# Cross-attention and a routed expert layer on one core: six sum slots, sums three blocks late, expert weights from ScalarE's queue

### What does this kernel compute?

```python
x = x + mha(layernorm(x), ctx, ctx)          # 16 heads, causal mask, Wq Wk Wv Wo of 512x512
# expert layer: the position s alone picks one of 8 experts
scores = einsum('sp,tp->st', pe, sign(tile_sigs)); idx = argmax(scores, -1)
y_all = einsum('bsd,tod->bsto', layernorm(x), W) + b
x = x + take_along_axis(y_all, idx4, axis=2)[:, :, 0]
```

### What does the change do?

The sums (y2) and the scatter semaphores get six slots in place of three. Products go through six PSUM banks in place of two, four of them those of the attention scores. The high and low parts of x get three slots in place of two, in memory that the finished row buffers leave. VectorE's loop is reordered: the sum of block j follows the low part of block j + 3, and one transpose stands ahead of the low part. At the seam the expert weights are loaded from ScalarE's DMA queue in place of SyncE's; the first high parts move one tile earlier; GpSimd no longer splits half of expert 1, which VectorE takes; the splits of experts 6, 7 and 3 follow the first low parts. The normalised rows are stored ahead of the biased ones, each with its own semaphore, and SyncE waits for the normalised ones alone.

The same edits in the path for masks that are not causal, which this input doesn't take, are left out below.

```diff
+        X2 = 3
+        x2_hi = sb("x2_hi", [P, X2, DM], F32R)
+        x2_lo = sb("x2_lo", [P, X2, DM], F32R)
+        sb("rest_of_rows", [P, 2 + 2 + 2 * DM])
...
-        def store_rows(sp, rows, batch, half, ring):
-            sp.dma_start(y_rows[rows, :], y_biased[:, ring, :]).then_inc(y_stored[ring], 16)
+        def store_quarters(sp, batch, half, ring):
             dst = x_quarters.rearrange("(i b) s f -> b s i f", i=KC)
             sp.dma_start(dst[batch, half * P:(half + 1) * P] if isinstance(batch, int) else
                          dst[batch, half * P:(half + 1) * P].rearrange("a s i f -> (a s) i f"),
-                         y_normal[:, ring, :].rearrange("p (i f) -> p i f", i=KC)).then_inc(y_stored[ring], 16)
+                         y_normal[:, ring, :].rearrange("p (i f) -> p i f", i=KC)).then_inc(quarters_stored[ring], 16)
+        def store_rows(sp, rows, ring):
+            sp.dma_start(y_rows[rows, :], y_biased[:, ring, :]).then_inc(y_stored[ring], 16)
...
             def store_y(t):
+                sp.wait_ge(y_normal_ready, t + 1)
+                store_quarters(sp, t // 2, t % 2, t % 2)
                 sp.wait_ge(y_biased_ready, t + 1)
-                sp.wait_ge(y_normal_ready, t + 1)
-                store_rows(sp, slice(t * P, (t + 1) * P), t // 2, t % 2, t % 2)
...
-                    if t == h.tiles - 5:
-                        sp.wait_ge(kt_done, h.groups)
-                        sp.wait_ge(q_done, KC * h.groups)
-                        sp.wait_ge(v_done, h.groups)
-                        load_expert_set(sp, FIRST_FREE)
-                    if t == h.tiles - 2:
-                        sp.wait_ge(s_done, h.tiles)
-                        sp.wait_ge(s_drained, h.tiles)
-                        load_expert_set(sp, LATER_FREE)
                 store_y(h.tiles - 2)
                 store_y(h.tiles - 1)
-                load_expert_set(sp, LAST_FREE)
                 for b in range(2):
-                    sp.wait_ge(y_stored[b], 32 * h.tiles // 2)
+                    sp.wait_ge(quarters_stored[b], 16 * h.tiles // 2)
...
-                expert_low(pool, 1, 0, 0)
-                expert_low(pool, 1, 1, 1).then_inc(wf_lo_pool, 1)
...
             def y_normalise(t):
                 y = y_sb[:, t % 2, :]
                 act.wait_ge(y_ready, t + 1)
-                wait(act, y_stored[t % 2], 32 * (t // 2))
+                wait(act, quarters_stored[t % 2], 16 * (t // 2))
...
                     pt_copy(t)
                     if t == 0:
                         exps(1)
+                    if t == h.tiles - 3:
+                        expert_high(act, 0)
                     if t == h.tiles - 2:
-                        expert_high(act, 0)
-                    if t == h.tiles - 1:
                         expert_high(act, 2)
                     if q == 1 and g + 2 < h.groups:
                         ctx_high(g + 2)
                     if q == 2 and g + 2 < h.groups:
                         xt_high(g + 2)
                     ot_high(t)
+                    if t == h.tiles - 3:
+                        expert_high(act, 1)
                     if t + 2 < h.tiles:
                         exps(t + 2)
                     if q == 0 and g + 1 < h.groups:
...
                         q_copy(g + 2, 0)
                     if t >= 2:
                         y_normalise(t - 2)
-                    if t == h.tiles - 2:
-                        expert_high(act, 1)
+                    if t == h.tiles - 5:
+                        act.wait_ge(kt_done, h.groups)
+                        act.wait_ge(q_done, KC * h.groups)
+                        act.wait_ge(v_done, h.groups)
+                        load_expert_set(act, FIRST_FREE)
+                    if t == h.tiles - 3:
+                        act.wait_ge(s_done, h.tiles)
+                        act.wait_ge(s_drained, h.tiles)
+                        load_expert_set(act, LATER_FREE)
                 y_normalise(h.tiles - 2)
                 expert_high(act, 4)
                 y_normalise(h.tiles - 1)
+                act.wait_ge(op_done, h.tiles)
+                load_expert_set(act, LAST_FREE)
                 for t in (5, 6, 7, 3):
...
+                    if t == h.tiles - 2:
+                        expert_low(dve, 1, 0, 1)
+                expert_low(dve, 1, 2, 3)
                 residual(h.tiles - 1)
                 y_moments(h.tiles - 1)
                 dve.wait_ge(y_ready, h.tiles)
-                expert_low(dve, 2).then_inc(wf_lo_dve, 1)
+                dve.wait_ge(wf_lo_pool, 1)
+                expert_low(dve, 2).then_inc(wf_lo_ready, 3)
...
-        y2 = sb("y2", [P, 3, DM])
+        y2 = sb("y2", [P, R, DM])
...
-        scattered = [sem(f"scattered_{r}") for r in range(3)]
+        scattered = [sem(f"scattered_{r}") for r in range(R)]
+        def product_bank(r):
+            return pA[:, r, :] if r < 2 else pS[:, (r - 2) // 2, (r % 2) * 512:(r % 2) * 512 + 512]
...
             def scatter(j):
                 pool.wait_ge(y2_ready, j + 1)
                 pool.indirect_dma_start(out, bass.IndirectOffsetOnAxis(ap=scatter_rows[:, j:j + 1], axis=0),
-                                        y2[:, j % 3, :], None, bounds_check=last_row, oob_is_err=False)\
-                    .then_inc(scattered[j % 3], 16)
+                                        y2[:, j % R, :], None, bounds_check=last_row, oob_is_err=False)\
+                    .then_inc(scattered[j % R], 16)
...
         def experts_scalar(act):
             def high(j):
                 act.wait_ge(x2t_ready, j + 1)
-                wait(act, f_done, j - 1)
-                act.copy(x2_hi[:, j % 2, :], x2t[:, j % 2, :]).then_inc(x2_hi_ready, 1)
+                wait(act, f_done, j + 1 - X2)
...
             def low(j):
                 dve.wait_ge(x2_hi_ready, j + 1)
-                dve.tensor_tensor(x2_lo[:, j % 2, :], x2t[:, j % 2, :], x2_hi[:, j % 2, :].bitcast(F32), ALU.subtract)\
+                dve.tensor_tensor(x2_lo[:, j % X2, :], x2t[:, j % 2, :], x2_hi[:, j % X2, :].bitcast(F32), ALU.subtract)\
                     .then_inc(x2_lo_ready, 1)
             def finish(j):
                 dve.wait_ge(f_done, j + 1)
-                if j >= 3:
-                    dve.wait_ge(scattered[j % 3], 16 * (j // 3))
+                if j >= R:
+                    dve.wait_ge(scattered[j % R], 16 * (j // R))
                 dve.wait_ge(gathered[j % R], 16 * (j // R) + 16)
-                dve.tensor_tensor(y2[:, j % 3, :], pA[:, j % 2, :], yg[:, j % R, :], ALU.add).then_inc(y2_ready, 1)
-            dve.wait_ge(wf_lo_pool, 2)
-            dve.wait_ge(wf_lo_dve, 2)
-            dve.sem_inc(wf_lo_ready, 3)
+                dve.tensor_tensor(y2[:, j % R, :], product_bank(j % R), yg[:, j % R, :], ALU.add).then_inc(y2_ready, 1)
             expert_low(dve, 4)
             expert_low(dve, 5)
             transpose(0)
-            transpose(1)
-            expert_low(dve, 6)
-            low(0)
-            for j in range(NR):
+            for j in range(NR + X2):
                 if j + 1 < NR:
-                    low(j + 1)
-                if j + 2 < NR:
-                    transpose(j + 2)
-                if j == 0:
-                    expert_low(dve, 7)
+                    transpose(j + 1)
+                if j == X2:
                     expert_low(dve, 3).then_inc(wf_lo_ready, NE - 3)
-                finish(j)
+                if j < NR:
+                    low(j)
+                if 1 <= j <= 2:
+                    expert_low(dve, 5 + j)
+                if j >= X2:
+                    finish(j - X2)
...
             def product(k, n, e):
                 j, r = at(k, n)
-                wait(pe, y2_ready, j - 1)
+                wait(pe, y2_ready, j + 1 - R)
                 pe.wait_ge(x2_lo_ready, j + 1)
-                hi, lo = x2_hi[:, r % 2, :], x2_lo[:, r % 2, :]
+                hi, lo = x2_hi[:, r % X2, :], x2_lo[:, r % X2, :]
                 for c in range(KC):
                     for m, (a, part) in enumerate(((hi, 0), (hi, 1), (lo, 0))):
                         o = (part * KC + c) * DM
                         w = wf_hl[:, bass.ds(e, 1), o:o + DM].rearrange("p a n -> p (a n)")
-                        mm = pe.matmul(pA[:, r % 2, :], a[:, c * P:(c + 1) * P], w,
+                        mm = pe.matmul(product_bank(r), a[:, c * P:(c + 1) * P], w,
                                        start=(c == 0 and m == 0), stop=(c == KC - 1 and m == 2))
                 mm.then_inc(f_done, 1)
```

More of the change, by code:

```diff
@@ L176, in kernel_program @@
         late_raw.close()
[L177 to L180, removed]
+        row_stack = ExitStack()
+        y_sb = sb("y", [P, 2, DM + 2], F32, row_stack)
+        y_biased = sb("y_biased", [P, 2, DM], F32, row_stack)
+        y_normal = sb("y_normal", [P, 2, DM], F32, row_stack)
+        sb("rest_of_late_raw", [P, 2 * DM], F32, row_stack)
         attn_stack = ExitStack()
@@ L282, in kernel_program @@
         attn_stack.close()
```

(65 more changed lines are left out.)

1 line of the change is left out of this document (removed).

### What did one profiled run look like?

How to read it: one execution, slowest core, us unless ns; L and a number is a source line. 1 busy time by engine, 2 the same in 40 slices (tenths; PEclk the granted TensorE clock), 3 DMA queues, 4 the chain that set the end, 5 groups by cost and what they waited for, 6 DMA issues and landing times.

```text
span 949.2 us, 16909 instructions
## 1 busy us (share of the span) xinstructions
PE 874.8 (92%) x5416; PEld 697.5 (73%) x5417; DVE 723.4 (76%) x1028; ACT 431.7 (45%) x761; POOL 639.2 (67%) x833
## 2 busy tenths in 40 slices
PE   6999999999999999999999999999727888888896
PEld 4778887887888788788878878887515766767675
DVE  5999878788887888887787888779857656656664
ACT  5545555564555556455555645555461112112121
POOL 4687777586676758767676866764674666666664
PEclk9999999999999999999999999999978999999999
DMA  9513242324324232432424243231886777877772
GB/s 348 175 35 111 79 141 84 124 72 153 104 87 143 82 124 74 151 110 82 144 80 124 78 148 106 86 90 66 291 264 196 241 240 241 243 235 238 247 242 86
DMA packets 123123, 141.59 MB, mean 149 GB/s; under 512 B 16128, under 2 KB 89376, under 8 KB 120992
## 3 DMA queue, kind: packets, MB, share of 16 engines
q1 hardware_dynamic: 111296, 104.69, 35.2%
q0 software_dynamic: 11360, 35.66, 11.5%
q10 hardware_dynamic: 384, 0.21, 0.1%
HBM read 90.18 MB, written 51.90 MB: 150 GB/s over the span
## 4 chain that ended last, share of the span: by engine, by line
PE 71%; DVE 13%; another core or an unknown queue 6%; issue 4%; POOL 2%; DMA 1%; ACT 1%; SPq 1%; DVEq 0%; ACTq 0%; POOLq 0%
PE pS L1429 26%; PE pA L1429 18%; PE pA L1717 7%; PE pS L1487 7%; PE pA L1510 6%; PE pT L1498 5%; DVE y L1674 3%; DVE x2t L1661 2%; DVE x_lo L1666 1%; PE pS L1455 1%; POOL wf_hl L310 1%; DVE s L1281 1%; DVE wf_hl L310 1%; DVE row L1277 1%
## 5 line engine op out<-in xcount | busy, mean ns | idle before, releaser
L1717 PE MATMUL pA<-wf_hl,x_hi 128*128 x560 | 176.5, 397 | 48.3 <-DVE x_lo L1666 45.8
L1717 PEld LDWEIGHTS pA<-wf_hl,x_hi 128*128 128x128 f32 x560 | 104.3, 189 | 78.9 <-issue 58.3
L1272 DVE TENSOR_TENSOR s<-pS,bias 128x1024 f32<-128x1024 f32 x64 | 77.8, 1216 | 82.6 <-PE pS L1487 82.1
L1651 ACT CAST x_hi<-x2t 128x512 fp32r<-128x512 f32 x70 | 43.4, 620 | 183.7 <-remote 88.4
L1632 POOL DMA_INDIRECT out_dram<-y,scatter_rows x70 | 79.2, 1131 | 69.9 <-DVE y L1674 55.4
L1060 POOL TENSOR_TENSOR s<-s,row 128x1024 f32<-128x1024 f32 x64 | 121.7, 1902 | 2.6 <-DVE row L1292 2.6
L1176 ACT CAST ot_hi<-pA 128x512 fp32r<-128x512 f32 x64 | 37.6, 587 | 178.3 <-PE pA L1510 178.3
L1429 PE MATMUL pA<-wo_hi,ot_hi 128*128 128x512 f32 x256 | 108.9, 425 | 5.9 <-DVE ot_lo L1296 5.9
L1036 POOL TENSOR_SCALAR y_mom<-y_mom 128x1 f32<-128x1 f32 x64 | 13.8, 216 | 149.3 <-DVE y_mom L1312 147.9
L1674 DVE TENSOR_TENSOR y<-pA,yg 128x512 f32<-128x512 f32 x70 | 47.6, 680 | 83.3 <-remote 60.4
L1717 PE MATMUL pA<-wf_hl,x_lo 128*128 x280 | 109.7, 392 | 0.0
(11 more groups left out here) (126 smaller groups left out, 1919.0 us busy)
## 6 DMA issues: line engine op xcount, KB each, us to landing
xq<-x_scratch SPq DMA_DIRECT2D x280, 64.0 KB
xt_raw<-in_x_t SPq DMA_DIRECT2D x16, 1024.0 KB, 6.8
x<-in_x SPq DMA_DIRECT2D x64, 256.0 KB, 3.2
y_scratch<-y_biased SPq DMA_DIRECT2D x64, 256.0 KB, 2.1
x_scratch<-y_normal SPq DMA_DIRECT2D x64, 256.0 KB, 2.8
wf_hl<-in_wf SPq DMA_DIRECT2D x8, 1024.0 KB, 9.0
ctx_raw<-in_ctx_t SPq DMA_DIRECT2D x32, 128.0 KB, 2.8
mask_early<-in_mask SPq DMA_DIRECT2D x1, 1536.0 KB, 11.3
```

The source lines that it names most:

```text
L1272: dve.tensor_tensor(h.s_sb[:, t % h.c, :].rearrange("p (h k) -> p h k", h=H), pS[:, 0, :].rearrange("p (h k) -> p h k", h=H), h.bias[:, t ...
L1717: mm = pe.matmul(pA[:, r % 2, :], a[:, c * P:(c + 1) * P], w, start=(c == 0 and m == 0), stop=(c == KC - 1 and m == 2))
```

### How fast was the old version?

| | |
|---|---|
| time, median of 3 runs | 950.22 us (949.5 to 950.38) |
| the profiled execution's own time | 951.01 us, span 949.2 us |
| busy TensorE (PE) | 874.8 us, 92% of the span |
| busy VectorE, ScalarE, GpSimd | 723.4, 431.7, 639.2 us |
| idle ahead of the expert matmuls (high part of x) | 48.3 us, 45.8 of it ended by the low part of x |
| chain that ended last | PE 71%, VectorE 13%, another core or an unknown queue 6% |

### Faster or slower?

The edit cost 1.3% of the run time.

The changed kernel takes 962.84 us (median of 6 runs, 962.12 to 964.27) against 950.6 us for the kernel before on the same chip: 1.0128 of it, 95% interval 1.0114 to 1.0142. It is slower, by about 12 us. The profiled execution took 962.32 us by its own time, its span is 960.5 us (951.01 and 949.2 before).

A forecast was written before the change was run, and what follows sets the result against it. The prediction took the expert stage, from about 717 us, as the bound, its gaps set by sums waiting for scatter slots: 950 - 24 (loop) - 4 (seam) = 922 us, with 909 to 939 us holding it 8 times in 10.

The forecast's parts named there:

- a chain that did not set the pace: Expert stage: low part of x waits on VectorE behind a sum, which waits for a scatter to free its slot.
- A gap of 1.33 us stands behind a sum that waits for the scatter to free one of three slots: Expert stage: TensorE's 1.33 us gap ends with x's low part, behind a sum that waited 3.17 us, read as the scatter.
- With the sum out of the chain TensorE runs three blocks ahead, at 2.90 us a block in place of 3.24: 24 us saved: Expert loop: six scatters, six product banks and three x slots give the head start; estimated 2.90 us a block, 24 us saved.
- the cost of the order (36 us): Expert stage: upper bound on the saving without gaps, 70 x (3.24 - 2.72) = 36 us, not all expected.
- At 2.72 us a block the DMA share would be 0.93, so queues grow and some waits return: Expert stage: DMA engines busy 0.78 at 3.24 us a block, 0.93 at 2.72; the reason for expecting 2.90.
- The seam gives 4 us: Before the first product at 717.06 us: later 2.25 us weight split, relieved GpSimd and normalised-row store save 4 us in all.
- Slower, about 955 us, if the DMA engines limit, gathers come late or ScalarE's loads hold up the last tiles: Slower case: wait moves to gathers, sums return slots later, ScalarE's weight loads delay last tiles' copies; about 955 us, chance 0.03.

### Why was the prediction wrong?

The main cause: the rewritten expert loop, with its three-block head start, carries the whole loss of 12 us. With the expert loop of before put back into the changed kernel (its order, two product banks, two slots for the parts of x at an address 16 bytes on, and the old places of three weight splits), and with the rest of the change left in, it took 952.77 us, 1.0008 of the kernel before (0.9996 to 1.002), in place of 1.0128. The new order attacks a chain that did not set the pace, and it lets TensorE run on into the thing that did.

What did set the pace, in both kernels, goes with the gathers that GpSimd issues. While it issues one gather and one scatter a block, SyncE's sequencer at times spends 0.7 us on a register move that otherwise takes 0.03, and some products are known to be complete only microseconds after their last matmul. Without the 70 gathers the kernel before took 921.75 us (0.968), with no gap between its matmuls and each sum 0.04 us behind the end of its product, and the changed one 925.13 us (0.9713). In the kernel before the delay shows as 21 short and regular stops, mostly of 1.3 to 1.55 us. In the changed one TensorE streams on for longer, its own sequencer falls into slow steps (54 records of 0.64 to 0.76 us in place of 9), and the stops become irregular, up to 2.67 us. These records of TensorE's go with the new loop but do not set its price: with two slots for the parts of x in place of three, which also puts the sums two blocks late in place of three, there were 10, and the kernel took 966.46 us (1.0152).

Step by step:

- *A gap of 1.33 us stands behind a sum that waits for the scatter to free one of three slots.* Wrong. This is the step the rest hung on. In the trace before, the scatter whose slot the sum at 803.75 us needed had landed at about 798.5 us; the sum's product had ended at 801.24 us and was reported as done at 803.73 us. The "remote" releaser was TensorE's own completion, told 2.5 us late. ScalarE shows the same: its next high part needed no scatter and no gather, only that product and x transposed at 800.57 us, and it started within 0.06 us of the sum. From the timeline of the kernel before (the product's last matmul, then the high part):

```profile
800.85 0.39 PE L1717 MATMUL pA<-wf_hl,x_lo 128*128 x1
...
803.80 0.62 ACT L1651 CAST x_hi<-x2t 128x512 fp32r<-128x512 f32 x1 [4.57 <-remote]
```

Six slots in the kernel before, and nothing else, gave 952.23 us (1.0005).
- *With the sum out of the chain TensorE runs three blocks ahead, at 2.90 us a block in place of 3.24: 24 us saved.* The order changed as described: between 740 and 930 us x waits on average 0.7 us from landing to its transpose (7.8 before), and the sum comes 15.3 us after the transpose (8.4 before). But over the stage a block took 3.38 us (236.4 / 70) against 3.22 (225.1 / 70). Summed over the matmuls, the gaps between products shrank by 4.4 us, and 5.6 us of stalls inside products, 4.4 us of half clock and 3.9 us of wider spacing came in. The size of the gapless block was right: 2.72 us was measured in the kernel before without gathers. What I took for the cost of the order (36 us) was nearly all the cost of the late completions: 32.5 us of stops in the kernel before, none without gathers.
- *At 2.72 us a block the DMA share would be 0.93, so queues grow and some waits return.* The share rests on the lower of two windows (0.78 and 0.81), and it was not the reason for anything: in the changed kernel it was 0.71 to 0.79, and with the output rows unwritten it was 0.56 while the time stayed at 963.3 us (1.0134).
- *The seam gives 4 us.* Mis-sized: the first product came 0.2 us sooner. From the last matmul of the attention stage to it there were 20.4 us in place of 21.7 (20.4 to 21.1 in four traces with the whole new seam, 21.7 to 22.9 in three with the old one), so the seam gave 1 to 2 us. The split of weights was out of the way and the last store of normalised rows was issued 0.9 us sooner, but it took 6.09 us to land in place of 2.90; a load of 1 MB of expert weights had just been issued ahead of it from ScalarE's queue. That this load delayed it is argued from the order, which goes with the longer time in every trace; no run changed the order alone. With the old loop back, which takes the later splits out again, and the new loads and stores kept, the kernel was no faster than before.
- *Slower, about 955 us, if the DMA engines limit, gathers come late or ScalarE's loads hold up the last tiles.* The side was the right one, but not the way to it. Gathers landed some 14 us ahead of the sums that used them, the DMA engines had room, and the attention stage's last matmul ended at 695.0 to 697.0 us in the traces with ScalarE's loads against 695.4 to 695.9 with SyncE's. The price was too small as well.

Of the 12 us, some 3 have a separate and small cause. The new parts of x lie at an address from which matmuls follow each other every 234 ns in place of 227; moved by 16 bytes, with nothing else changed, the kernel took 961.91 us (1.0100), and the spacing was 227 again. The rest, some 9 us, appears only together with the gathers: without them the two kernels differ by 3.4 us, about what the spacing is worth.

Two natural explanations of the slower fetches were tried and fell. With two slots for the parts of x in place of three the kernel took 966.46 us (1.0152), so it is not the third slot. With half of the fetches issued by ScalarE, to relieve SyncE, VectorE's waits for fetched x were gone (53.0 us in the changed kernel between 740 and 930 us), and it still took 963.42 us (1.0126), though ScalarE's high parts then came later.

The Trainium skill, "Perfetto Trace Analysis", section "DMA Optimizations", says that spreading DMAs over several issuing engines may help where the making of descriptors is the bottleneck; with half of the fetches moved to ScalarE the ratio of 1.0126 shows no help here.

What stays open: whether it is the issuing of the gathers by GpSimd, or their reads from HBM, that slows the others (the scatters' traffic is ruled out, their issuing is not, and no run left out the issue and kept the reads). Nor was the loop taken apart further: the six product banks and the new order of VectorE's work were not tried one without the other, so which of them costs the 9 us beside the address is not shown; two x slots in place of three did not help.

### What carries over to other kernels?

Before a wait with an unnamed releaser is put down to a ring of buffers, look up when the ring's last user landed and when the producer ended; here both were there in the trace, with a second engine released by the same product at the same time, and would have shown a completion told 2.5 us late. A run that leaves one stream out (here the gathers) says in one step what that stream costs the stage, while a deeper pipeline only lets the fast engine run on into the same limit. An engine with short, regular stops can be better off than one with a head start and a few long stops: here the clock stayed at its higher level through the one and not through the other.

### What did the runs show of the hardware?

- Sequencers slowed together. Where GpSimd had been issuing for over 60% of the last 2 us and TensorE was busy for over 80% of them, SyncE issued the fetches of a block 0.93 us apart on average in the changed kernel and 0.86 us before (80 issues each). They came 0.58 us apart where TensorE was as busy but GpSimd issued for under 30% (14 issues, changed kernel), and 0.54 us where GpSimd issued as much but TensorE was busy for under half (16 issues, kernel before). The slow pace shows only where both come together. GpSimd's own issues changed little: 1.01 us a gather and 1.04 a scatter, against 0.99 and 1.13 before.
- The Trainium skill, "SBUF — State Buffer", section "Who interferes with whom", states of SBUF's ports that the one contention is over those that VectorE and GpSimd share, and that TensorE and ScalarE wait on nobody. What is slowed here is TensorE's sequencer, whose slow records number 54 in the changed kernel and 3 in the same kernel without gathers; no run shows that a port has a part in it, nor which part of the chip links the engines.
- The completion of a product can reach other engines long after its last matmul ends by the profile: 2.5 us in the kernel before, 6.6 us in one case of the changed kernel. That the next product follows directly is not enough for it: without the gathers every product of the old loop followed directly, and all 70 completions were acted on within 0.04 us.
- The granted clock fell from its higher level (2.4 GHz) to half of it (1.2 GHz) around stops of TensorE of 2.67, 2.36 and 1.91 us in the changed kernel, and not at those of 1.74, 1.63 and 1.62 us. In the kernel before, with stops mostly of 1.3 to 1.55 us, it stayed at the higher level from 720.4 to 945.7 us.
- An address mattered by 16 bytes: the 128x512 matmuls with rounded fp32 parts of x as the loaded weights followed each other every 234 ns at one place and 227 ns at the other.
